# Attention with top-2 experts on one core: three PSUM banks for scores, one for both expert products

## What was changed

The score area grows from two banks to three, one for each of the three places of a head; the bank comes from `dnbank`. While heads run, the second product of a tile is written over the first product in `upbank`, and `up` of tile k waits for `osl` of tile k-1. The tiles behind the heads (from tile 61 on, before from tile 64) take turns over three pairs of banks (before: two), and `up` of tile k waits for `osl` of tile k-3, where `up` waited for `mid` and `down` for `osl` of tile k-2.

```diff
--- before.py
+++ after.py
@@ -25,7 +25,7 @@
 
 Q_ORDER, Q_BANK, Q_COL = [3, 2, 0, 1], [0, 1, 1, 2], [0, 0, 384, 0]
 STEP_TILES = [[0], [1, 2], [3], []]
-BEFORE_IN_BANK = [-1, 0, 0, 1]
+BEFORE_IN_BANK = [-3, -1, -1, 0]
 SHARERS = [1, 3, 3, 4]
 
 ERING, TRING, MRING = 4, 3, 6
@@ -79,7 +79,7 @@
 U = [MOE_FIRST[g] + int(MOE_EVERY[g] * i) for g in range(NS) for i in range(TILES[g])]
 QUAD_TILES = [[TILE0[g] + i for i in range(4 * q, min(4 * q + 4, TILES[g]))] for g in range(NS) for q in range(QUADS[g])]
 
-FREE_BANKS = min(k for k, at in enumerate(U) if at >= B * STEPS + 12)
+FREE_BANKS = min(k for k, at in enumerate(U) if at >= B * STEPS + 4)
 QUAD_SET = [g for g in range(NS) for q in range(QUADS[g])]
 TILE_SET = [g for g in range(NS) for i in range(TILES[g])]
 TILE_QUAD = {k: q for q, ks in enumerate(QUAD_TILES) for k in ks}
@@ -287,10 +287,9 @@
         z = sb("z", [P, NT, C])
         osb = sb("osb", [P, NT, C])
 
-        sbank = ps("sbank", [P, 2, 512])
+        sbank = ps("sbank", [P, CHUNKS, 512])
         tbank = ps("tbank", [P, CHUNKS, 512])
         upbank = ps("upbank", [P, 512])
-        dnbank = ps("dnbank", [P, 512])
         misc = ps("misc", [P, 512])
 
         qk_dram = [nc.dram_tensor(f"{n}_scratch", (B, 3, HD, H, T), BF16).ap() for n in "qk"]
@@ -382,9 +381,11 @@
         def tile_banks(k):
 
             if k < FREE_BANKS:
-                return upbank, dnbank, 1
-            back = 2 if k >= FREE_BANKS + 2 else 1
-            return (tbank[:, 0, :], tbank[:, 1, :], back) if k % 2 else (upbank, dnbank, back)
+                return upbank, upbank, k - 1
+            pairs = [(sbank[:, 0, :], sbank[:, 1, :]), (upbank, sbank[:, 2, :]), (tbank[:, 0, :], tbank[:, 1, :])]
+            turn = (k - FREE_BANKS) % len(pairs)
+            last = k - len(pairs) if k - len(pairs) >= FREE_BANKS else FREE_BANKS - 1 if turn == 1 else -1
+            return pairs[turn][0], pairs[turn][1], last
 
         block = ctx.enter_context(nc.Block())
 
@@ -770,7 +771,7 @@
 
                         act.wait_ge(s_trans, CHUNKS * (h - ERING + 1))
                     a.activation(ering[:, h % ERING, P_OFF[q]:P_OFF[q] + w],
-                                 sbank[:, (CHUNKS * h + Q_BANK[i]) % 2, Q_COL[i]:Q_COL[i] + w], ACT.Exp,
+                                 sbank[:, Q_BANK[i], Q_COL[i]:Q_COL[i] + w], ACT.Exp,
                                  bias=nmax[:, h % ERING, i:i + 1],
                                  accum_out=den[:, h % ERING, i:i + 1]).then_inc(s_exp, 1)
 
@@ -996,7 +997,7 @@
                     w = P * (Q_ORDER[i] + 1)
                     dve.wait_ge(s_scores, NT * h + SHARERS[i])
                     v.tensor_reduce(nmax[:, h % ERING, i:i + 1],
-                                    sbank[:, (CHUNKS * h + Q_BANK[i]) % 2, Q_COL[i]:Q_COL[i] + w], AX.X,
+                                    sbank[:, Q_BANK[i], Q_COL[i]:Q_COL[i] + w], AX.X,
                                     ALU.max, negate=True).then_inc(s_max, 1)
                 if sub == 2 and h < B * H:
                     reciprocal_den(h, 0)
@@ -1094,10 +1095,12 @@
                 pe.wait_ge(s_wl[k % WRING], 16 * (k // WRING + 1))
                 if i == 0:
                     pe.wait_ge(misc_emptied, USE["xg", q])
-                bank, _, back = tile_banks(k)
-                if k >= back:
-                    pe.wait_ge(s_mid, k - back + 1)
+                bank, _, last = tile_banks(k)
+                if last >= 0:
+                    pe.wait_ge(s_osl, last + 1)
                 if k >= FREE_BANKS:
+                    pe.wait_ge(s_exp, NT * B * H)
+                if k >= FREE_BANKS + 2:
                     pe.wait_ge(s_mod, CHUNKS * B * H)
                 for c in range(NC):
                     ins = t.matmul(bank[:, P * c:P * (c + 1)], wr[:, k % WRING, W_UP + P * c:W_UP + P * (c + 1)],
@@ -1106,9 +1109,7 @@
 
             def down(k):
                 pe.wait_ge(s_mid, k + 1)
-                _, bank, back = tile_banks(k)
-                if k >= back:
-                    pe.wait_ge(s_osl, k - back + 1)
+                bank = tile_banks(k)[1]
                 for c in range(NC):
                     ins = t.matmul(bank[:, 0:C], mid[:, k % MIDRING, c, :],
                                    wr[:, k % WRING, W_DOWN + C * c:W_DOWN + C * (c + 1)], start=(c == 0), stop=(c == NC - 1))
@@ -1124,7 +1125,7 @@
                     if Q_COL[i] == 0 and BEFORE_IN_BANK[i] + NT * h > 0:
 
                         pe.wait_ge(s_exp, BEFORE_IN_BANK[i] + NT * h)
-                    bank = sbank[:, (CHUNKS * h + Q_BANK[i]) % 2, Q_COL[i]:Q_COL[i] + w]
+                    bank = sbank[:, Q_BANK[i], Q_COL[i]:Q_COL[i] + w]
                     t.matmul(bank, stack[0][:, h % SRING, P * q:P * (q + 1)], stack[1][:, h % SRING, 0:w],
                              start=True, stop=False)
                     t.matmul(bank[:, P * q:w], identb[:, :], causal[:, :], start=False, stop=True).then_inc(s_scores, 1)
```

## The program it belongs to

```python
att = where(causal, einsum('bhqd,bhkd->bhqk', q, k) / sqrt(hd), -inf)
probs = softmax(att)
fire = sigmoid(softplus(steepness) * (probs - abs(threshold) * 0.1))
lk = sigmoid(leak)
mod = probs * (fire + lk * (1 - fire))
mod = mod / (sum(mod, -1) + 1e-8)
y = einsum('bhqk,bhkd->bhqd', mod, v)
x = layernorm(x + y @ W_proj + b_proj)

t = x @ W_in + b_in
route = normalised top-2 of softmax(t @ W_gate + b_gate)
mid = relu(einsum('nd,edh->neh', t, W1) + b1)
eout = einsum('neh,ehd->ned', mid, W2) + b2
out = layernorm(x + einsum('ne,ned->nd', route, eout) @ W_out + b_out)
```

## The kernel as it stood

| what | before |
|---|---|
| time, median of 3 runs | 1012.24 us (1011.65 to 1018.33) |
| profiled execution: its time, its span | 1013.53 us, 1011.8 us |
| mean granted clock of TensorE | 0.902 of full speed |
| busy: TensorE, VectorE, ScalarE, GpSimd | 720.4, 687.9, 617.1, 600.8 us |
| TensorE idle just before line 1128 (scores) | 148.3 us, of it released by ScalarE's line 772: 121.1 us |
| GpSimd idle just before line 570 | 264.1 us, of it released by VectorE's line 813: 262.2 us |

### Profiler output for the unedited kernel

The page is one execution under the profiler, slowest core; times in us unless marked ns, Lnnn a source line. Parts: engine busy times, 40 slices in busy tenths (PEclk is TensorE's granted clock), DMA queues, the critical chain, the costliest instruction groups (busy, mean ns, idle before and its releaser), DMA issues.

```text
span 1011.8 us, 18583 instructions
## 1 busy us (share of the span) xinstructions
PE 720.4 (71%) x5753; PEld 560.9 (55%) x5753; DVE 687.9 (68%) x1936; ACT 617.1 (61%) x1584; POOL 600.8 (59%) x814
## 2 busy tenths in 40 slices
PE   2557666677788768776787788768787786877642
PEld 1335454446566645554666566647666574766641
DVE  2644887777778778775888788878787882463232
ACT  3756976977688658775887588778575571100000
POOL 4635563965476448785755388678665593452615
PEclk9979987988899889775999899989998997989895
DMA  2981201322233123211354344334453354877641
GB/s 74 237 209 48 48 27 46 123 68 75 73 103 95 64 76 106 76 53 42 116 145 120 92 136 145 119 93 145 141 148 102 108 153 128 259 226 228 203 136 35
DMA packets 86066, 116.85 MB, mean 115 GB/s; under 512 B 10404, under 2 KB 66127, under 8 KB 85967
## 3 DMA queue, kind: packets, MB, share of 16 engines
q1 hardware_dynamic: 81870, 107.26, 36.8%
q0 software_dynamic: 4096, 8.40, 2.7%
HBM read 92.99 MB, written 26.82 MB: 118 GB/s over the span
## 4 chain that ended last, share of the span: by engine, by line
PE 29%; DVE 21%; issue 17%; ACT 12%; POOL 10%; DMA 6%; SPq 5%; POOLq 0%; ACTq 0%; DVEq 0%; PEldq 0%
ACT ering L772 6%; DVE modt L825 5%; PE tbank L1059 5%; PE misc L1072 5%; DVE nmax L998 5%; PE dnbank L1113 4%; ACT tring L720 3%; PE upbank L1103 3%; PE misc L1020 3%; PE sbank L1128 3%; POOL ering L570 3%; POOL og L646 3%; PE misc L1027 2%; DMA o_scratch<-osl 2%; DVE mid L975 2%
## 5 line engine op out<-in xcount | busy, mean ns | idle before, releaser
L570 POOL TENSOR_TENSOR ering<-ering,rden 128x512 f32<-128x512 f32 (+3 forms) x512 | 357.0, 721 | 264.1 <-DVE rden L813 262.2
L772 ACT ACTIVATE ering<-sbank,nmax 128x512 f32<-128x512 f32 (+3 forms) x512 | 269.0, 529 | 101.4 <-DVE nmax L998 96.9
L720 ACT ACTIVATE tring<-tbank,hb,hs 128x512 f32<-128x512 f32 (+1 forms) x384 | 264.7, 712 | 62.9 <-PE tbank L1059 59.1
L825 DVE SCALAR_TENSOR_TENSOR modt<-tring,ha,tbank 128x512 f32<-128x512 f32 (+1 forms) x384 | 249.5, 650 | 77.2 <-ACT tring L720 76.1
L998 DVE TENSOR_REDUCE nmax<-sbank 128x1 f32<-128x512 f32 (+3 forms) x512 | 236.6, 483 | 69.3 <-PE sbank L1130 68.0
L1128 PE MATMUL sbank<-kstack,qstack 128*128 128x512 bf16 (+3 forms) x512 | 152.4, 325 | 148.3 <-ACT ering L772 121.1
L1059 PE MATMUL tbank<-ident,ering 128*128 128x128 f32 x1280 | 215.5, 294 | 7.5 <-POOL ering L570 7.5
L1059 PEld LDWEIGHTS tbank<-ident,ering 128*128 128x128 f32 x1280 | 156.6, 153 | 29.6 <-POOL ering L570 10.7
L1128 PEld LDWEIGHTS sbank<-kstack,qstack 128*128 128x128 bf16 x512 | 52.6, 103 | 203.2 <-ACT ering L772 141.8
L772 ACT ACTIVATION_READ_ACCUMULATOR ering<-sbank,nmax 128x1 f32 x512 | 105.6, 206 | 0.0
L1130 PE MATMUL sbank<-causal,identb 128*128 128x128 bf16 x512 | 104.8, 231 | 0.0
(11 more groups left out here) (152 smaller groups left out, 820.5 us busy)
## 6 DMA issues: line engine op xcount, KB each, us to landing
wr<-w_scratch SPq DMA_DIRECT2D x99, 578.0 KB, 4.1
qstack<-q_scratch SPq DMA_DIRECT2D x192, 32.0 KB
xg<-x_scratch SPq DMA_DIRECT2D x21, 256.0 KB, 3.1
o_scratch<-osl SPq DMA_DIRECT2D x21, 256.0 KB, 4.7
q_scratch<-qpart SPq DMA_DIRECT2D x24, 128.0 KB, 3.0
k_scratch<-kpart SPq DMA_DIRECT2D x24, 128.0 KB, 2.6
kstack<-k_scratch SPq DMA_DIRECT2D x32, 96.0 KB
x_scratch<-osb SPq DMA_DIRECT2D x2, 1472.0 KB, 11.2
```

The source lines that it names most:

```text
L570: g.tensor_tensor(e, e, rden[:, h % ERING, i:i + 1].to_broadcast([P, w]), ALU.mult).then_inc(s_prob, 1)
L720: a.activation(tring[:, n % TRING, 0:w], tbank[:, c, 0:w], ACT.Tanh, bias=hb[:, h % H:h % H + 1], scale=hs[:, h % H:h % H + 1]).then_inc(s ...
L772: a.activation(ering[:, h % ERING, P_OFF[q]:P_OFF[q] + w], sbank[:, (CHUNKS * h + Q_BANK[i]) % 2, Q_COL[i]:Q_COL[i] + w], ACT.Exp, bias=nm ...
L825: v.scalar_tensor_tensor(modt[:, mod_place(h), CHUNK_OFF[c]:CHUNK_OFF[c] + w], tring[:, n % TRING, 0:w], ha[:, h % H:h % H + 1], tbank[:, ...
```

## Timing with the edit

The kernel now needs 1.5% less time.

| what | before | after |
|---|---|---|
| time, median | 1011.94 us (1010.19 to 1018.33, 4 runs) | 998.99 us (996.27 to 999.84, 4 runs) |
| ratio, 95% interval | 1 | 0.9854 (0.9821 to 0.9887) |
| span of the profiled execution | 1011.8 us | 994.5 us |
| busy: TensorE, VectorE, ScalarE, GpSimd | 720.4, 687.9, 617.1, 600.8 us | 710.4, 687.2, 614.6, 600.0 us |
| mean granted clock of TensorE | 0.902 | 0.903 |

The kernel is 1.5% faster. The mean granted clock is the same, and so is the engines' work: TensorE's 710.4 us lack the records of 64 score products, which the trace after does not hold. 15.5 of the 17.3 us of span are gone by the last exponential. (The DMA strip of the page before reads 2981201322233123211354344334453354877641; it stands further up with three digits too many.)

What follows compares the result with a forecast made beforehand. Until about 845 us no engine was taken as full; a circle of waits between engines bounds the heads. Some 25 us saved there should reach the end nearly whole: 1012 - 25 = 987 us, 80% between 960 and 1013 us.

Steps and rivals of the forecast that it cites:

- the last tiles: Last tiles: no loss expected; the addition starting at 933.22 takes 0.29 us, the next first product starts at 934.49, released by weights.
- the wait goes, and the work stays: While heads run: most of TensorE's 99.2 us waiting for ScalarE before scores goes; the change adds no work.
- what the wait is worth to the others: Under the heads: some 25 us saved out of VectorE's 44.5 us of direct waiting for scores.
- the second way: Under the heads: little saved of VectorE's 58.2 us for ScalarE's tanh, which waits 41.1 us for transposes behind stalled scores.
- GpSimd as a limit: Under the heads: transposes, seven steps after a head, still wait for GpSimd; no size given.
- less where tiles are dense: Tiles every four steps: smaller saving, as the next first product waits for an addition planned one step earlier; no size.
- The other side: Under the heads: shared expert bank stalls some 60 tiles 0.5 us each, about 30 us more, 1042 us; slower by over 1%: 0.13.

## Review

### Why the prediction was right in direction and range, and too high in its gain

The change gave the attention scores a third PSUM bank, taken from the second expert product, which now shares a bank with the first. The kernel went from 1011.94 to 998.99 us, ratio 0.9854 (0.9821 to 0.9887): 13 us where 25 were forecast. Forecast were 987 us, between 960 and 1013 us, with a chance of 0.67 for faster by over 1%.

**The cause.** The gain is the shorter waits of TensorE for ScalarE's exponential before a score bank is written, and nothing else in the change that can be measured. With all of the change but the old waits the kernel took 1013.42 us, ratio 1.0009 (0.9987 to 1.0030). From there to the whole change is 0.9845, about 16 us; a second pair of kernels, which differ in the score banks alone and use two pairs of banks in the last tiles, gives 0.981, about 19 us. Roughly two thirds of it belong to one wait: the fourth score tile of a head (256 columns) used to wait for the exponential of its own head's first tile, whose scores stand only two steps earlier in TensorE's order. TensorE stood 90.5 us before this tile in the kernel before. With that wait alone relaxed the kernel took 1001.73 us, ratio 0.9910 (0.9877 to 0.9943). The share is a rough one, as the granted clock differed too: its mean was 0.900 in these runs and 0.895 in those with the old waits. Over 20 runs of the kernel before, a clock higher by 0.01 went with a time shorter by 3.6 us (a line through them), so some 2 of the 12 us between the two kernels may be the clock's, by this estimate.

**Right: the wait goes, and the work stays.** In the source view of the score product, TensorE and its weight loads together, the idle time until an exponential fell from

```profile
  ACT ering L772: 262.9, 273
```

to

```profile
  ACT ering L773: 23.1, 48
```

(total us, times), while VectorE's busy time stayed the same, 687.9 and 687.2 us.

**Mis-sized: what the wait is worth to the others.** This is the step of the forecast's sum that failed. The forecast took 25 us out of VectorE's 44.5 us of waiting for scores (130 to 845 us). That wait ended at 40.5 us. For the most part VectorE's wait did not fall together with TensorE's wait for a bank. Laid side by side in the timeline of the kernel before, the 60.9 us in which VectorE stood before a maximum between 30 and 831 us fall mainly on work of TensorE's: 19.7 us on the scores themselves, 10.5 on the value products, 9.8 on transposes; 8.7 more on the load of the keys, and only 0.7 us on TensorE's idle time for ScalarE before scores. Some of that work was late because of earlier stalls, but the wait that remains after the change shows that this was a small part. The forecast gave little to the second way, over ScalarE's tanh and the transposes, and there it was right: ScalarE's wait for transposes went from 41.1 to 38.1 us, VectorE's for the tanh from 58.2 to 62.3. VectorE's whole idle time in the heads fell from 175 to 160 us, a few microseconds each before the maximum (3.9), before the expert maximum (5.9), before the product with the tanh (3.5) and before the addition (1.2). So the forecast's 25 us should have been some 15, spread over four places, none of them near the size of TensorE's 99 us. The changed kernel's window from 500 to 625 us has VectorE busy for 83% of the time, as before.

**Where TensorE's freed time went.** Into waits further down its own queue: its idle time before transposes, for GpSimd's normalised exponentials, rose from 7.5 to 44.2 us, and before the second expert product, for VectorE's `mid`, from 9.8 to 26.9 us. TensorE came earlier to work whose inputs were not there yet. The forecast named GpSimd as a limit, and I then thought that GpSimd's own time explained the small gain. It does not: with GpSimd's product cut to half of the columns, the other half left undivided, the kernel with two score banks took 988.14 us (ratio 0.9747) and the one with three 970.24 us (0.9602), so the third bank was worth 0.9602 / 0.9747 = 0.985, the same as with the full product. The halving took 23 us off the kernel before and 0.9602 / 0.9854 = 0.974, about 26 us, off the changed one; a part of both may be the granted clock, 0.912 in the mean with the halved product and 0.896 in the kernel before.

**Right in direction, wrong in its reason: less where tiles are dense.** The forecast expected a smaller saving where an expert tile starts every four steps. The two sequences with a tile every eight steps went from 199.9 to 189.6 us, the four with a tile every five or four steps from 418.1 to 415.1 us. In the pair of kernels that differ in the score banks alone it was 195.6 to 189.4 and 420.0 to 418.0 us. But the reason given, that the next first product waits for the addition of the tile before, is not borne out: under the heads of the changed kernel it did so three times in 61 tiles, for 5.3 us in all, and with the shared expert bank and two score banks the whole kernel took 1012.98 us, ratio 1.0019 (0.9997 to 1.0041). With GpSimd's product halved the third bank was worth 8.2 us in those four sequences, so GpSimd may hold them; that rests on one execution of each kernel, and the cause stays open.

**Right: the last tiles.** From the last exponential to the end the span was 181.1 us before and 179.3 us after. Two pairs of banks there in place of three gave 996.16 us, ratio 0.9833 (0.9795 to 0.9871), no slower than the whole change. A first product in the last tiles waits for its weights (in the changed kernel the addition it needs was done 0.9 us before it started), so the third pair has nothing to give.

**The other side.** The forecast's way to a slower kernel, TensorE held behind VectorE for 0.5 us in each of 60 tiles, 1042 us, did not come: sharing the expert bank with two score banks costs at most 0.4%, and TensorE stood 4.6 us in all for such an addition there.

**Why the products share a bank.** The Trainium skill, PSUM — Partial Sum Buffer, section "PSUM bank collisions raise a hardware error", says that TensorE, ScalarE and VectorE must be kept apart by semaphores for each bank and quadrant, whatever columns they touch. By that rule the short second product (128 columns) could stand beside a score tile of 256 columns, or beside the third chunk of the transposes, only with waits for that tile's readers as well; no run here shows it, and no kernel with the products kept apart in this way was tried.

### What to carry to other kernels

A wait that fills a row of the profile can be worth far less than its length: 99 us of TensorE's waiting were worth 16 to 19 us here, as VectorE, the busiest engine of the heads, had hardly been standing for that wait. Before counting a wait of VectorE for TensorE as a result of TensorE's stall, look in the timeline at what TensorE does in those microseconds: here it mostly worked. A ring of buffers should be judged wait by wait: of three waits that the third bank relaxed, the one with the shortest lead brought roughly two thirds.

### What the runs showed of the hardware

Halving GpSimd's product also made operations of VectorE shorter that had not been touched. The first layernorm's four operations of 128x128 take 0.34 us each as a rule. In one place of the kernel before the four took 2.96 us while GpSimd's product ran, 2.19 us of it in the second of them. Timeline of the kernel before:

```profile
644.92 2.96 DVE L863 SCALAR_TENSOR_TENSOR t<-res,mv,rstd 128x128 f32<-128x128 f32 x4
645.37 1.83 POOL L570 TENSOR_TENSOR ering<-ering,rden 128x512 f32<-128x512 f32 x2
```

VectorE started ahead of GpSimd and was not done before 647.88, 0.7 us behind GpSimd's end at 647.20; four operations at 0.34 us would have ended at 646.3. The same shows elsewhere: eleven of the 32 operations took over 600 ns, each ran beside GpSimd's products, and each ended some 0.15 us behind the end of one of them. In ten of them GpSimd's row starts first; in the longest VectorE's does, and it spans two products. And the tile view of `t`, shortest, median and longest duration in ns, first in the kernel before, then with the product halved:

```profile
L863 DVE SCALAR_TENSOR_TENSOR t<-res,mv,rstd x32: 330/342/2194, 142.9 to 869.5; 128x128 f32<-128x128 f32 x32
```

```profile
L863 DVE SCALAR_TENSOR_TENSOR t<-res,mv,rstd x32: 327/342/743, 144.8 to 850.6; 128x128 f32<-128x128 f32 x32
```

The longest fell from 2194 to 743 ns, and VectorE's busy time in the whole kernel from 687.9 to 680.3 us; 4.5 of these 7.6 us are this operation's. This operation reads `res` and `rstd` from SBUF and writes there, and TensorE's next transposes of `misc` waited for it, 1.86 us in the execution above, with everything queued behind them. The Trainium skill, SBUF — State Buffer, section "SBUF: two separate sides", says that GpSimd and certain VectorE operations (with two inputs in SBUF, or in a two-port mode) take one pair of ports in turns and block each other for a whole instruction. It also says that the one that starts first keeps the ports. Ten of the eleven rows agree with both; the 2194 ns agree with the first alone, as VectorE's row starts 0.2 us ahead there. That the port is the cause was not isolated here. What of the 23 us that the halving took off the kernel before comes from these operations, what from the shorter way to the transposes and what from the clock stays open.
